# Value products of all heads in one visit, and a table load behind the copy of the turned q

## The diff under test

In the order of steps, the value products of all heads (`attend` 0 and 1) now stand together, after the second half of the scores. The last transposes of the probabilities, the value projection, the spread of the reciprocals and the transposes of the normalised tile come earlier, with the first two exponentials between them. On ScalarE, the activation that loads the exponentials' table again after the second gate of a round is issued behind the copy of the turned q instead of directly behind the gate, where a copy of q still follows.

```diff
@@ plan_layers
         add("squares", s - 1)
-        add("spread", s - 3)
+        add("p_transpose", s - 3, 3)
         add("exp", s - 2, 0)
-        add("exp", s - 2, 1)
-        add("attend", s - 3, 0)
+        add("rope_sin", s - 1)
+        add("project_v", s - 2)
         if phase == 3:
             add("mlp_out", s - 11)
-        add("p_transpose", s - 3, 3)
-        add("rope_sin", s - 1)
+        add("spread", s - 3)
+        add("exp", s - 2, 1)
+        add("ln_transpose", s - 5)
         add("window_scores", s - 2, 1)
         if phase == 3:
             add("finish_mean", s - 11)
-        add("ln_transpose", s - 5)
         add("load", s + 2)
         add("bias", s - 8)
-        add("project_v", s - 2)
+        add("attend", s - 3, 0)
         add("attend", s - 3, 1)
@@ act
+                    gelu_count = 0
                     for s in steps:
...
                             act.copy(out, turn_bank.rearrange("p (k q) -> p k q", k=OC)).then_inc(turn_taken, 1)
+                            if s.kind == "turn_q" and gelu_count:
+                                act.wait_ge(warmed, gelu_count - 1)
+                                act.activation(table_warm[:], zero_col[:], ACT.Exp).then_inc(warmed, 1)
+                                gelu_count = 0
...
-                            if s.part % 2:
+                            if s.part % 2 and n + 7 + s.part // 2 < ALL:
+                                gelu_count = s.count
+                            elif s.part % 2:
                                 act.wait_ge(warmed, s.count - 1)
                                 act.activation(table_warm[:], zero_col[:], ACT.Exp).then_inc(warmed, 1)
```

## The program it belongs to

```python
def _layer(x, wqkv, qs, ksc, wo, lg, lb, w1, b1, w2, b2):
    h = shift_token(x)
    q, k, v = heads(split(h @ wqkv, 3))            # 8 heads of 64
    q, k = rotary_xpos(l2norm(q) * qs, l2norm(k) * ksc)
    o = local_attention(q, k, v)                   # windows of 128, own and previous
    x = x + merge(o) @ wo
    h = layernorm(shift_token(x)) * lg + lb
    a, g = split(h @ w1 + b1, 2)
    return x + (a * gelu(g)) @ w2 + b2
```

## Where the time went without the edit

| what | value |
|---|---|
| time, median of 3 runs (lowest to highest) | 4417.81 us (4415.21 to 4424.78) |
| the profiled execution: its time, its span | 4413.32 us, 4411.5 us |
| granted TensorE clock, mean | 0.983 of full speed |
| TensorE matmul busy | 4181.2 us, 95% |
| TensorE weight load busy | 2565.2 us, 58% |
| VectorE busy | 3524.4 us, 80% |
| ScalarE busy | 3090.3 us, 70% |
| GpSimd busy | 2225.9 us, 50% |

### Its profile

One profiled execution on the slowest core, in us unless ns is written; L12 is line 12 of the kernel. 1 busy time (PEld: TensorE's weight loads), 2 busy tenths in 40 slices (PEclk: granted clock), 3 DMA queues, 4 the chain that ended last, 5 costly groups with the idle time before them and its releaser, 6 DMA issues.

```text
span 4411.5 us, 90095 instructions
## 1 busy us (share of the span) xinstructions
PE 4181.2 (95%) x28544; PEld 2565.2 (58%) x28544; DVE 3524.4 (80%) x8110; ACT 3090.3 (70%) x7003; POOL 2225.9 (50%) x3208
## 2 busy tenths in 40 slices
PE   5999999999999999699999999999999999999997
PEld 2223232323233322478787788877777878778886
DVE  4898989898988896477777777777788888888886
ACT  1687777777777787376767767676677676776764
POOL 6545454545555440355555555554455555555552
PEclk7999999999999999799999999999999999999998
DMA  3000000000000000100000000001111010110100
GB/s 83 11 11 21 11 21 11 22 10 23 9 24 17 7 16 11 54 29 25 25 22 28 24 25 25 21 29 35 33 37 32 28 33 28 35 32 28 33 23 27
DMA packets 133395, 112.52 MB, mean 26 GB/s; under 512 B 22440, under 2 KB 130896, under 8 KB 132944
## 3 DMA queue, kind: packets, MB, share of 16 engines
q1 hardware_dynamic: 128576, 106.23, 8.0%
q10 hardware_dynamic: 4368, 0.54, 0.1%
HBM read 70.55 MB, written 27.26 MB: 22 GB/s over the span
## 4 chain that ended last, share of the span: by engine, by line
PE 53%; ACT 3%; DVE 2%; POOL 1%; issue 1%; DMA 0%; SPq 0%; POOLq 0%; ACTq 0%; DVEq 0%
PE l_psum L911 11%; PE l_psum L913 10%; PE l_psum L912 10%; PE l_psum L1066 6%; PE l_psum L1092 5%; PE l_psum L1075 5%; PE l_psum L1054 2%; PE l_psum L1081 2%; PE l_psum L1107 1%; ACT L1228 1%; PE l_psum L1033 1%; ACT l_gate L1224 1%; DVE l_probs L1279 0%; POOL l_work_a L1391 0%; PE l_psum L1137 0%
## 5 line engine op out<-in xcount | busy, mean ns | idle before, releaser
L477 DVE TENSOR_REDUCE a_row_max<-a_psum 128x1 f32<-128x512 f32 x2048 | 1305.1, 682 | 95.4 <-PE a_psum L363 81.8
L431 ACT ACTIVATE a_probs<-a_psum 128x512 f32<-128x512 f32 x2048 | 1130.8, 605 | 351.0 <-PE a_psum L379 346.7
L363 PE MATMUL a_psum<-a_stacks 48*128 48x512 f16 x2048 | 682.7, 387 | 8.6 <-DVE a_row_max L477 7.1
L379 PE MATMUL a_psum<-a_stacks 50*128 50x512 f16 x2048 | 650.5, 382 | 17.5 <-ACT a_probs L431 15.2
L386 PE MATMUL a_psum<-a_probs,a_v_ones 128*17 128x512 f32 x4096 | 539.0, 598 | 0.0
L379 PEld LDWEIGHTS a_psum<-a_stacks 50*128 50x128 f16 x2048 | 151.5, 93 | 644.1 <-issue 543.1
L1197 ACT ACTIVATE l_probs<-l_probs,l_neg_max 128x256 f32<-128x256 f32 (+1 forms) x1024 | 496.5, 489 | 11.2 <-DVE l_neg_max L1279 11.2
L1391 POOL TENSOR_TENSOR l_work_a<-l_work_a,l_work_b 128x512 f32<-128x512 f32 x256 | 395.1, 1543 | 185.0 <-DVE l_work_a L1269 183.2
L1190 ACT COPY l_probs_t<-l_psum 128x512 f32<-128x512 f32 (+1 forms) x512 | 284.7, 556 | 277.0 <-PE l_psum L1075 272.8
L1279 DVE CUSTOM_DVE_ANT_0 l_probs<-l_psum,b_mask 128x256 f32<-128x256 f32 (+1 forms) x1024 | 355.2, 404 | 130.9 <-PE l_psum L1066 129.5
L1383 POOL TENSOR_TENSOR l_inv_norm<-l_clipped,b_exponent 128x16 f32<-128x16 f32 x128 | 375.8, 2936 | 10.7
(11 more groups left out here) (164 smaller groups left out, 9973.0 us busy)
## 6 DMA issues: line engine op xcount, KB each, us to landing
l_x<-x_scratch SPq DMA_DIRECT2D x128, 128.0 KB, 5.1
l_rope<-rope_scratch SPq DMA_DIRECT2D x128, 128.0 KB, 4.5
a_x_in<-x SPq DMA_DIRECT2D x8, 1024.0 KB, 5.4
a_x_res<-x SPq DMA_DIRECT2D x8, 1024.0 KB, 5.3
x_scratch<-a_x_out SPq DMA_DIRECT2D x64, 128.0 KB, 1.8
x_scratch<-l_x_out SPq DMA_DIRECT2D x64, 128.0 KB, 4.3
l_x_in<-x_scratch SPq DMA_DIRECT2D x64, 128.0 KB, 4.5
out<-l_x_out SPq DMA_DIRECT2D x64, 128.0 KB, 1.7
```

The costliest lines, as they stand in the source:

```text
L363: pe.matmul(max_banks[s.n % 3], stacks[rows, s.slot, 0, pair, s.t * P:(s.t + 1) * P], stacks[rows, s.slot, 1, pair, s.part * HALF:(s.part ...
L379: pe.matmul(score_banks[s.n % 3], k_rows, q, start=True, stop=True).then_inc(scores_ready, 1)
L431: act.activation(probs[:, s.n % (2 * GRP)], score_banks[s.n % 3], ACT.Exp, scale=float(INV_SCALE)).then_inc(probs_ready, 1)
L477: dve.tensor_reduce(row_max[:, s.part, s.j, s.t:s.t + 1], max_banks[s.n % 3], AX.X, ALU.max, negate=True)\
```

## Forecast, written ahead of the run

TensorE, nearly always busy in the two layers (about 2,400 us), was taken as the bound. Gains of 20, 10 and 8 us, together 38, against 10 us added: 4417.8 - 38 + 10, about 4390 us, range 4350 to 4430.

## On the chip

The edit cost 1.2% of the run time.

The change makes the kernel slower: 4469.9 us (median of 4 runs, 4467.8 to 4470.65) against 4417.58 us before (now four runs), a ratio of 1.0117 with a 95% interval from 1.0104 to 1.0129. The profiled execution took 4467.8 us, with a span of 4465.8 us and a mean granted TensorE clock of 0.981 (0.983 before).

The account below looks back on a forecast made before the run.

Parts of the forecast that it names:

- VectorE's split ahead of the maxima: In the layers, the split delays ScalarE's third exponentials and the gates; TensorE stalls 0.3 us in 32 steps, 10 us added.
- the way to slower: ScalarE's order: gate 1 us later in tail steps, scores' banks 0.5 us in 64 others, 32 us each: 4444 us; slower 0.22.
- The table load: Turned k no longer waits behind ScalarE's load, 26 us; mostly given back, transposes 0.25 us earlier in 32 groups: 8 us gained.
- the value products in one visit: In the layers, TensorE enters the value products once per tile instead of twice: at most 32 us, 20 taken as gain.
- the covered copies: TensorE's transposes no longer closely follow the reciprocal's copy: 5.2 us per 1,000, some 12 in all, 10 us taken as gain.

## Looking back

### Why the prediction was wrong

The forecast was a gain of 28 us, to 4390 us, with a range from 4350 to 4430; the kernel took 4469.9 us, 52 us more than before. The main gain that was forecast came; two costs, one mis-sized and one overlooked, took more than the change gave.

**The main cause: VectorE's order.** The new list of steps puts the split of the normalised tile ahead of the maxima of the second half of the scores. The split waits for ScalarE's scale and shift, which stands behind two exponentials; in one round of the changed kernel VectorE was idle for 1.12 us over scores that were ready. The banks of the scores come free late, and the MLP's matmuls, which use the same banks, wait: 55.3 us at 121 matmuls, against 3.5 us before, and 100.7 us of idle weight loads, against 23.3. Exchanging these two steps for VectorE alone, with all the rest of the change in place, brought the kernel from 4469.9 to 4384.96 us and these waits of the matmuls to 2.5 us. Exchanging them on all engines gave 4399.69 us, and with the table load put back as well 4373.33 us against 4437.9 us without the exchange: 65 to 70 us, whichever way the load stands.

The forecast had seen this delay: it named VectorE's split ahead of the maxima and gates that come later, and it took 0.3 us in 32 tail rounds, 10 us. The step that failed is the path of that term, and with it the number of rounds. It followed the delay through the gate to the projection of k in the tail rounds only. That wait exists and was sized about right: the idle weight loads in front of this projection grew from 13.0 to 26.9 us over 29 groups, 0.48 us each. But the shorter path, from the maxima straight to the MLP's next matmul through the shared banks, was in the forecast only as a part of "the way to slower", at 0.5 us in 64 rounds, put down to ScalarE's order, in a case for 4444 us that was left out of the sum; slower at all had a chance of 0.22. It measured 0.46 us, at 121 matmuls, in nearly every round that has MLP work.

**The table load.** The forecast said that the turned k would no longer wait behind the load, that ScalarE's chain would keep its length and that 8 us would be won. That the wait for the copy of q goes was right (26.7 us of idle weight loads before, 0.9 after). The step that failed is the multiplication: the chain was read in a tail round, and the other rounds were taken as not affected. In the rounds of the first and second MLP parts the load had stood mostly in time that ScalarE would have spent waiting for the turned q. In a round of the kernel before, the load ran from 2961.80 to 2963.08 while the turned q was written (matmuls from 2962.26), and the copy of k ended at 2965.31, 0.4 us ahead of the next transposes' weight loads. Behind the copy of q the same 1.28 us stands between q and k: in a round of the changed kernel ScalarE waited for the turned q and then began the load at 2911.10, and the transposes loaded 0.81 us late, by the wait for the copy of k. With the moved load alone the kernel took 4444.49 us, 25 us more than before; the rounds of the first and second MLP parts lost 0.60 and 0.62 us each, and the tail rounds won 0.33 us, much as the forecast had it for them (0.25 us). Within the whole change, putting the load back won 32 us, and 26 us when the normalised tile was put back as well.

The Trainium skill, "ScalarE: Activation LUTs", section "What ACT_TABLE_LOAD costs", gives about 1283 ns for the load and about 1380 ns more for a drain at every switch. The trace agrees with the first figure (1.28 us) and shows no drain: in the changed kernel's round the load began 0.02 us after the copy of q had ended, and the next activation 0.01 us after the load. Behind each of the 186 loads from 1990 us on the next activation began within 0.02 us.

**The gains.** The forecast took 20 us for the value products in one visit. This was right in kind: in the changed kernel TensorE's busy time in the value products fell from 249.6 to 224.0 us, and the idle weight loads in front of them from 63.8 to 34.8 us. With both costs taken out, by the normalised tile and the table load put back, the kernel took 4373.33 us, 46 us less than before, and that idle time was 19.5 us. The forecast had reckoned with a mean of 0.27 us per entry; in the kernel before, the entries behind the spread of the reciprocals cost 0.17 us each and those behind the projection of v 0.37 us, and in the kernel of 4373.33 us the entries that are left cost 0.17 us each: the dearer half is what went. In the changed kernel, where they follow the scores, they cost 0.33 us each.

The 10 us for the covered copies rested on a wrong scaling. The row of 5.2 us in 1,000 us was taken as some 12 us in the whole of the layers, but its six waits all lie between 3031 and 3242 us, around the passage from one layer to the next, and from 1990 us to the end there are no others. They are gone in the changed kernel, and no run shows that this gave 10 us. How the 46 us divide among the merged visit and the steps drawn ahead was not run.

The Trainium skill, "TensorEngine Tiling (Array Packing)", section "Key Properties", says that changing the tiling mode drains TensorE. The idle time in front of the value products, 0.17 to 0.37 us each before, agrees with that, since they load 64 columns and their neighbours 128 columns or 64 rows; no run here changes the mode alone, so that the mode is its cause is not shown.

### What to carry to other kernels

When one list of steps orders several engines, a move that is right for one engine is a move on all of them: for each engine ask which of its steps now stands behind a longer chain, and who waits for the step behind it. Work that waits for another engine (here a split behind ScalarE) belongs behind work that is ready and frees a bank, and the two engines need not have the same order. A load or any other fixed cost that stands in idle time is free where it is: before moving it, look at every kind of round and not only the one where it hurts, since here it helped one round of four and hurt two.

### What was not expected of the hardware

In the kernel before, TensorE's weight loads stood idle nearly every time that they went over between three kinds of groups: weights with 128 rows and over 100 columns, the scores' weights with 64 rows, and the value products' with 64 columns. From 1990 us to the end the trace shows idle time at 934 of 948 such passages, 240 us in all, some waits for ScalarE among them; between neighbouring rows of the first kind it shows some at 66 of 8340. The mean idle time at a passage was 0.17 to 0.23 us behind transposes and 0.33 us behind the scores, mostly with no releaser named.

So the order of neighbouring groups on TensorE was itself worth time. The kernel before has eight such passages in a round, and going into the value products once instead of twice takes out two. With the transposes of the normalised tile ahead of the scores, the value products follow the scores directly and one more goes; between two kernels that differ in that order on TensorE alone, the time was 15 us shorter (4384.96 against 4399.69 us). That the missing passage is the reason is read from the idle rows and not shown by itself.
